# An edge phase of a graph network: three block slots, two steps ahead, batches written out

## What was changed

`a_low` and `a_high` get three slots, each with a PSUM bank of its own for the turned block and for the sum; the banks come from the column products, which now have one bank for each half of the edges instead of two. `turn`, `high_part` and `low_part` run two steps ahead of `multiply`, and past the end of a batch into the next. The weight is multiplied into `hot_b` (8 wide) on GpSimd instead of into `hot_a` (13 wide) on VectorE; `hot_a` becomes bf16. Columns are made at steps 0 and 1 of three instead of 1 and 2. All 25 batches are written out. The validity mask is made in place in `rowwise`.

```diff
...
+    DEEP, AHEAD = 3, 2
...
-        a_low = sb("a_low", [P, 2, 2, 2, P], F32R)
+        a_low = sb("a_low", [P, DEEP, 2, 2, P], F32R)
...
-        valid = sb("valid", [P, 2, SLOTS])
...
-        hot_a = sb("hot_a", [P, P, A_WAYS])
+        hot_a = sb("hot_a", [P, P, A_WAYS], BF16)
...
-        a_high = sb("a_high", [P, 2, 2, 2, P], F32R)
+        a_high = sb("a_high", [P, DEEP, 2, 2, P], F32R)
...
-        xb, yb = bank[0:2], bank[2:4]
-        ab = bank[4:6]
-        ob = bank[6:8]
+        xb, yb = bank[0], bank[1]
+        ab = bank[2:5]
+        ob = bank[5:8]
...
+        hot_b_made = sem("d_b_one_hots_made")
...
+
+        def slot_of(k):
+            return 1 if k == STEPS - 1 else k % DEEP
+
+        def freed(g, k):
+
+            return g * STEPS + (-3, 0, -1)[k] if k < DEEP else g * STEPS + k - (1 if k == STEPS - 1 else DEEP - 1)
+
+        def coming(g, s, k, ahead):
+            if k + AHEAD < STEPS:
+                return [(g, s, k + AHEAD)]
+            return [(g + 1, 1 - s, k + AHEAD - STEPS)] if ahead >= 1 else []
...
-        CUT_STEP, CONVERT_STEP, TURN_STEP = 9, 12, 15
-        HOT_B_STEP, HOT_A_STEP, WEIGH_STEP = 20, 21, 22
+        CUT_STEP, CONVERT_STEP, TURN_STEP = 8, 11, 14
+        HOT_B_STEP, HOT_A_STEP = 20, 21
...
-        def over_batches(eng, body):
-
-            body(0, 0, 0, 2)
-            body(1, 1, 0, 2)
-            with eng.Fori(1, BATCHES // 2 - 1) as i:
-                for s in range(2):
-                    body(i * 2 + s, s, i, 2)
-            for g in range(BATCHES // 2 * 2 - 2, BATCHES):
+        def over_batches(body):
+            for g in range(BATCHES):
...
-                for g in range(BATCHES):
+                def gather(g):
...
+                def weigh(g):
+                    pool.wait_ge(hot_b_made, g + 1)
+                    nc.gpsimd.tensor_tensor(hot_b[:, :, :], hot_b[:, :, :],
+                                            digits[:, g % 2, 3, :].unsqueeze(2).to_broadcast([P, P, B_WAYS]), ALU.mult
+                                            ).then_inc(hot_w_made, 1)
+                gather(0)
+                gather(1)
+                for g in range(BATCHES):
+                    weigh(g)
+                    if g + 2 < BATCHES:
+                        gather(g + 2)
+
...
-                    link(nc.vector.tensor_tensor(valid[:, :, :], runs[:, s, :, :, 1],
+                    valid = rowwise[:, 3, :].rearrange("p (r n) -> p r n", r=2)
+                    link(nc.vector.tensor_tensor(valid, runs[:, s, :, :, 1],
...
-                    nc.vector.tensor_tensor(rowwise[:, 3, :].rearrange("p (r n) -> p r n", r=2), valid[:, :, :],
-                                            runs[:, s, :, :, 2].bitcast(F32), ALU.mult).then_inc(weights_made, 1)
+                    link(nc.vector.tensor_tensor(found[:, :, :], found[:, :, :], valid, ALU.add))
+                    nc.vector.tensor_tensor(valid, valid, runs[:, s, :, :, 2].bitcast(F32), ALU.mult).then_inc(weights_made, 1)
...
-                    link(nc.vector.tensor_tensor(found[:, :, :], found[:, :, :], valid[:, :, :], ALU.add))
...
-                                            digits[:, s, 1, :].unsqueeze(2).to_broadcast([P, P, B_WAYS]), ALU.is_equal)
+                                            digits[:, s, 1, :].unsqueeze(2).to_broadcast([P, P, B_WAYS]), ALU.is_equal
+                                            ).then_inc(hot_b_made, 1)
...
-                def weigh(g, s):
-                    dve.wait_ge(hot_a_made, g + 1)
-                    nc.vector.tensor_tensor(hot_a[:, :, :], hot_a[:, :, :],
-                                            digits[:, s, 3, :].unsqueeze(2).to_broadcast([P, P, A_WAYS]), ALU.mult
-                                            ).then_inc(hot_w_made, 1)
-
...
+                    dve.wait_ge(hot_a_made, g + 1)
...
-                    n, w, slot = g * STEPS + k, srcs(k), (s + k) % 2
+                    n, w, slot = g * STEPS + k, srcs(k), slot_of(k)
...
-                    reached(dve, o_done, n - 1)
+                    reached(dve, o_done, freed(g, k))
...
-                    w, slot = srcs(k), (s + k) % 2
+                    w, slot = srcs(k), slot_of(k)
...
-                weigh(0, 0)
...
-                weigh(1, 1)
...
-                    low_part(g, s, 0)
...
-                        if k + 1 < STEPS:
-                            low_part(g, s, k + 1)
+                        for to in coming(g, s, k, ahead):
+                            low_part(*to)
...
-                            if k == WEIGH_STEP:
-                                weigh(g + 2, s)
...
-                over_batches(dve, body)
+                for k in range(AHEAD):
+                    low_part(0, 0, k)
+                over_batches(body)
...
-                    nc.scalar.copy(digits[:, s, :, :], xb[0][:, :].rearrange("p (f q) -> p f q", f=4)).then_inc(digits_kept, 1)
+                    reached(act, hot_w_made, g - 1)
+                    nc.scalar.copy(digits[:, s, :, :], xb[:, :].rearrange("p (f q) -> p f q", f=4)).then_inc(digits_kept, 1)
...
-                                              of[j % 2][:, 0:UNIT_I * HI].rearrange("p (i h) -> p h i", i=UNIT_I))
+                                              of[:, 0:UNIT_I * HI].rearrange("p (i h) -> p h i", i=UNIT_I))
...
-                    n, w, slot = g * STEPS + k, srcs(k), (s + k) % 2
+                    n, w, slot = g * STEPS + k, srcs(k), slot_of(k)
...
-                    reached(act, o_done, n - 1)
+                    reached(act, o_done, freed(g, k))
...
-                    high_part(g, s, 0)
...
-                        if k + 1 < STEPS:
-                            high_part(g, s, k + 1)
+                        for to in coming(g, s, k, ahead):
+                            high_part(*to)
...
-                        if ahead >= 1 and c < CHUNKS_IN and k % 3:
-                            keep_columns(g + 1, 1 - s, 2 * c + k % 3 - 1)
+                        if ahead >= 1 and c < CHUNKS_IN and k % 3 < 2:
+                            keep_columns(g + 1, 1 - s, 2 * c + k % 3)
...
-                over_batches(act, body)
+                for k in range(AHEAD):
+                    high_part(0, 0, k)
+                over_batches(body)
...
-                        last = nc.tensor.transpose(xb[0][:, f * P:(f + 1) * P], rowwise[:, f, :], ident[:, :])
+                        last = nc.tensor.transpose(xb[:, f * P:(f + 1) * P], rowwise[:, f, :], ident[:, :])
...
-                    reached(pe, a_kept, g * UNITS + j - 1)
+                    reached(pe, a_kept, g * UNITS + j)
...
-                                last = nc.tensor.matmul(to[j % 2][u * LO:(u + 1) * LO, i * HI:(i + 1) * HI],
+                                last = nc.tensor.matmul(to[u * LO:(u + 1) * LO, i * HI:(i + 1) * HI],
...
-                    n, w, slot = g * STEPS + k, srcs(k), (s + k) % 2
+                    w, slot = srcs(k), slot_of(k)
...
-                    reached(pe, low_made, n - 1)
+                    reached(pe, low_made, freed(g, k))
...
-                    n, w, slot = g * STEPS + k, srcs(k), (s + k) % 2
+                    n, w, slot = g * STEPS + k, srcs(k), slot_of(k)
...
-                    reached(pe, o_added, n - 1)
+                    reached(pe, o_added, freed(g, k))
...
-                        pe.wait_ge(a_kept, SECOND_TURN - 1)
+                        pe.wait_ge(a_kept, SECOND_TURN)
...
+                for k in range(AHEAD):
+                    turn(0, 0, k)
+
...
-                    turn(g, s, 0)
...
-                        if k + 1 < STEPS:
-                            turn(g, s, k + 1)
+                        for to in coming(g, s, k, ahead):
+                            turn(*to)
...
-                        if ahead >= 1 and c < CHUNKS_IN and k % 3:
-                            columns(g + 1, 2 * c + k % 3 - 1)
+                        if ahead >= 1 and c < CHUNKS_IN and k % 3 < 2:
+                            columns(g + 1, 2 * c + k % 3)
...
-                            pe.wait_ge(a_kept, (g + 1) * UNITS + 2 * (TURN_STEP // 3) - 1)
+                            pe.wait_ge(a_kept, (g + 1) * UNITS + 2 * (TURN_STEP // 3) + 2)
...
-                over_batches(pe, body)
+                over_batches(body)
```

## The computation

```python
xn = _layernorm(x, axis=-1)
# inside _L0_gnn_ref, mode 2
feature = feature - jnp.mean(feature, axis=0, keepdims=True)
std = jnp.std(feature, axis=0, ddof=1) + 0.0001
feature = feature / std
dst, src = (edge_index[0], edge_index[1])      # edge_index = jnp.stack([src, dst])
msg = edge_weight[:, None] * x[src]
support = jax.ops.segment_sum(msg, dst, num_segments=n)
output = support @ weight
return output + bias
...
x = x + _L0_gnn_ref(xn, edge_weight, ...) + _L0_mix_ref(xn[None], ...)[0]
x = x + _L0_ffn_ref(_layernorm(x, axis=-1)[None], ...)[0]
```

## Baseline

| | before |
|---|---|
| time, median of 3 (lowest, highest) | 2539.61 us (2538.53, 2542.07) |
| the profiled execution's own time | 2539.09 us |
| its span | 2537.4 us |
| TensorE busy | 2271.5 us (90%) |
| VectorE busy | 1975.6 us (78%) |
| ScalarE busy | 1057.3 us (42%) |
| GpSimd busy | 371.9 us (15%) |
| granted TensorE clock, mean | 0.939 |

### One profiled run, no edit

One profiled execution on the slowest core, in us unless ns is written; L12 is line 12 of the kernel. 1 busy time (PEld: TensorE's weight loads), 2 busy tenths in 40 slices (PEclk: granted clock), 3 DMA queues, 4 the chain that ended last, 5 costly groups with the idle time before them and its releaser, 6 DMA issues. The chain is left out here.

```text
span 2537.4 us, 67480 instructions
## 1 busy us (share of the span) xinstructions
PE 2271.5 (90%) x26460; PEld 2025.2 (80%) x26460; DVE 1975.6 (78%) x3235; ACT 1057.3 (42%) x2204; POOL 371.9 (15%) x396
## 2 busy tenths in 40 slices
PE   6999999999999999999999999999999985599882
PEld 3556679888888888889888888888888885599882
DVE  8766488888888888888888888888888867644455
ACT  4654324444333434344343334343444426355441
POOL 7260000000000000000000000000000004467332
PEclk9999999999999999999999999999999995599896
DMA  6112400111111111101111111111101403254555
GB/s 159 9 49 86 140 20 5 47 47 47 47 47 44 47 47 46 46 21 33 47 47 47 47 45 45 47 47 47 29 20 44 111 18 110 85 159 156 173 163 199
DMA packets 122106, 169.44 MB, mean 67 GB/s; under 512 B 10350, under 2 KB 97924, under 8 KB 121820
## 3 DMA queue, kind: packets, MB, share of 16 engines
q1 hardware_dynamic: 106044, 129.10, 17.9%
q0 software_dynamic: 15776, 36.02, 4.9%
HBM read 62.17 MB, written 102.90 MB: 65 GB/s over the span
## 5 line engine op out<-in xcount | busy, mean ns | idle before, releaser
L1024 PE MATMUL bank<-feat,a_high 128*128 128x256 f32 x4900 | 865.9, 301 | 70.9 <-DVE a_low L854 59.6
L1024 PEld LDWEIGHTS bank<-feat,a_high 128*128 128x128 f32 x4900 | 691.8, 197 | 96.8 <-DVE a_low L854 81.5
L854 DVE TENSOR_TENSOR a_low<-bank,a_high 128x512 fp32r<-128x512 f32 x625 | 420.3, 676 | 178.3 <-ACT a_high L953 174.4
L953 ACT CAST a_high<-bank 128x512 fp32r<-128x512 f32 x625 | 366.4, 590 | 342.0 <-PE bank L1011 341.9
L1024 PE MATMUL bank<-feat,a_low 128*128 128x256 f32 x2450 | 503.4, 288 | 0.0
L863 DVE TENSOR_TENSOR acc<-acc,bank 128x512 f32<-128x512 f32 x625 | 418.0, 669 | 64.9 <-PE bank L1024 60.6
L1024 PEld LDWEIGHTS bank<-feat,a_low 128*128 128x128 f32 x2450 | 391.1, 197 | 0.0
L845 DVE TENSOR_TENSOR hot_hi<-hot_a,hot_b 128x1664 f32<-128x1664 f32 x200 | 377.0, 1885 | 0.0
L999 PE MATMUL bank<-hot_hi,hot_lo 64*64 64x98 f32 x12800 | 361.7, 251 | 1.4 <-ACT digits L938 0.8
L945 ACT COPY a_more<-bank 128x392 f32<-128x392 f32 x416 | 181.9, 489 | 356.4 <-PE bank L999 356.4
L999 PEld LDWEIGHTS bank<-hot_hi,hot_lo 64*64 64x64 f32 x12800 | 285.0, 133 | 56.2 <-issue 5.4
(11 more groups left out here) (256 smaller groups left out, 2493.8 us busy)
## 6 DMA issues: line engine op xcount, KB each, us to landing
dispatched<-blank SPq DMA_DIRECT2D x26, 2080.0 KB, 12.6
rows<-dispatched SPq DMA_DIRECT2D x114, 130.0 KB
feat<-feat_rows SPq DMA_DIRECT2D x25, 512.0 KB, 4.4
feat_rows<-feat_out SPq DMA_DIRECT2D x24, 512.0 KB, 2.8
later_rows<-results SPq DMA_DIRECT2D x18, 640.0 KB, 6.0
out<-acc SPq DMA_DIRECT2D x9, 640.0 KB
acc<-in_x SPq DMA_DIRECT2D x2, 2048.0 KB, 18.5
later_rows<-in_w SPq DMA_DIRECT2D x16, 256.0 KB, 3.6
```

Of the source, the lines that this page charges most:

```text
L854: nc.vector.tensor_tensor(a_low[:, slot, :, 0:w, :].rearrange("p u t (e l) -> p (t e) u l", e=2), ab[slot][:, 0:w * 2 * P].rearrange("p (h ...
L953: nc.scalar.copy(a_high[:, slot, :, 0:w, :].rearrange("p u t (e l) -> p (t e) u l", e=2), ab[slot][:, 0:w * 2 * P].rearrange("p (h u l) -> ...
L1024: last = nc.tensor.matmul(ob[slot][:, t * D:(t + 1) * D], a[:, slot, u, t, :], feat[:, s, u, h, :], start=m == 0, stop=m == len(products) - 1)
```

## On the chip

Faster: a run takes 3.6% less time than it did.

The kernel after took 2448.22 us in the median of 3 runs (2445.73 to 2448.53), the kernel before 2539.61 us: a ratio of 0.9636, interval 0.9614 to 0.9657, faster by 91 us.

The account below looks back on a forecast made before the run. It took TensorE to set the edge phase's pace (busy 94%), VectorE close behind (86%), so only TensorE's idle time could be had. 50 (low part) + 18 (issue) + 10 (clock) = 78 us; 2539.6 - 78 = about 2461 us, range 2415 to 2500.

Parts of the forecast that it names:

- 68 us to waits that go: TensorE's waits in the edge phase: 50 us for VectorE's low part and 18 us of issue waits were to go.
- 50 of 57.5 us of waiting for the low part go: TensorE, 430 to 2090 us: three slots and splitting two steps ahead across batch ends take away 50 of 57.5 us.
- the single bank can be emptied within a step: Column bank: ScalarE's two copies of 489 ns were to fit within a step of about 2.9 us.
- The issue waits are the turn of the loop; half comes back in straight code: 18 us: TensorE's 36 us of issue waits, ascribed to the loop's turn: written out, half stays gained, 18 us.
- VectorE's relief earns the 50 us: VectorE before batch ends: losing hot_a's weighing, 43.4 us, about 1.9 us a batch, lets it keep up; 50 us, not more.
- The clock gives 10 us: TensorE's granted clock, 0.97 in the mean: part might come back with fewer gaps, 10 us.
- The rival, 5 us of issue waits a batch for new code (2560 us): Written-out code: 25 batches each pay 5 instead of 1.5 us, VectorE lifted little; about 2560 us; slower given 0.05.

## Looking back

### Why the prediction was right, and which of its terms were not

The forecast was 2461 us (2415 to 2500), faster by 78 us; measured were 2448 us, faster by 91. Direction and range held; the terms did not. It gave 68 us to waits that go, where 23 us went, and 10 us to the clock, where 44 us came back; that the two errors nearly cancelled was luck.

**The main cause, as the runs show it.** The change gains because turning and splitting the blocks of the adjacency matrix run further ahead of the product that uses them, in code whose loads are not held up. In written-out code with the new banks, slots and GpSimd multiply, but one step ahead and started anew in each batch, the kernel took 2528.6 us; with two steps ahead across the batch end it takes 2448.2 us: 80 us. Either way of running ahead suffices for most of it: two steps but a new start took 2446.7 us, one step but across the end took 2464.6 us. The batches written out are needed only as long as a 2 MB write starts at each batch end: the same new order in the loop took 2538.0 us, and 2458.4 us with that write sent 12 steps later. The shares therefore don't add up one by one: in the kernel before, writing out alone was worth 27 us (2515.0 us against 2542.1), in the new order 90. And the new column order, the banks, the third slot and GpSimd's multiply earn nothing by themselves: with all of them, written out but without running ahead, the 2528.6 us are about 14 us more than the 2515.0 us of the old order written out. From before to after the path is thus 27 us down, 14 up and 80 down. Which of them cost the 14 us was not taken apart.

**Where the 80 us lie.** The start-to-start distance of TensorE's column products (those that build the block for the next batch), from the last of a batch to the first of the next, is 10.59 us in the mean (9.6 to 10.9) with neither way and 8.82 us in the kernel after; from the first columns of a batch to its last it is 58.04 against 56.59 us. Over 24 batches that is 1.77 x 24 = 42 us and 1.45 x 24 = 35 us. Of the sum, 35 us are the clock: its share below full, times the time, adds up to 42 us from 400 to 1990 us with neither way and to 7 us in the kernel after. Among the columns, the distance over a step without columns is 4.89 us, against 4.73 us in the kernel after: at one of them VectorE makes the low part only after a hot_hi of 1.89 us and ends it 0.05 us before the product starts. At the batch end, too, TensorE waits for VectorE: between the end of hot_a and the first product of the next batch lie 7.05 us with neither way and 5.83 us with two steps and a new start, in all 23 batches. In the second case the low part of the last step but one is already made, and VectorE waits less for TensorE's sums (0.24 instead of 0.83 us at one end).

**"50 of 57.5 us of waiting for the low part go."** All of it went, but TensorE's idle time fell by only 23 us in all, since two new waits came that the prediction didn't have: 41.9 us for hot_hi in 23 waits and 23.8 us for the columns' copies in 24, one of each a batch. Columns now come at the first step of a batch, with hot_hi made only in the last step of the batch before; and the next batch's first block is turned two steps before the end, right behind the last columns. The prediction checked that the single bank can be emptied within a step, and it was, but it never asked who needs the last copy. With two steps and a new start in each batch instead, TensorE waited 2.5 us once a batch, and the time was the same (2446.7 us): the work ahead across the end traded one wait for two shorter ones.

**"The issue waits are the turn of the loop; half comes back in straight code: 18 us."** From 36 us they fell to 4.4. Half was given back because 6.3 us in three such waits, of up to 2.6 us, stood in code that was straight already. Those were not the fetching of code: the kernel before with nothing changed but its loop written out has 24 such waits (61.3 us), and 23 of them end 0.1 us after VectorE's first low part. They belonged to the new start, behind a hot_hi of 1.88 us. The term should have been larger. Nor were the 27.0 us of loop waits all that writing out is worth: in the old order it gave 27 us, while a wait of 2.6 us and 39 us of lowered clock stayed at the batch ends, in the new order 90 us.

**"VectorE's relief earns the 50 us."** Wrong. With all of the relief but without running ahead the kernel took 2528.6 us, against 2515.0 us of the kernel before written out, so the relief by itself earned nothing; with the multiply into the narrow hot_b back on VectorE the kernel took 2450.0 us, so its move to GpSimd earned nothing either. GpSimd's multiply of 1980 ns ran beside the making of hot_a and stretched it from 1882 to 2697 ns, so the move spared VectorE about 0.4 us a batch (1.22 less 0.82), and the whole change 1.1 us (1885 + 1885 ns before, 2697 after). Whether running ahead would gain as much with the old, wide multiply on VectorE was not run. The Trainium skill ("GPSIMD Engine Reference", section 1, Specifications) lists GpSimd's way to SBUF as shared with VectorE, in contention where VectorE has two inputs in SBUF; the comparison has two, and the two durations agree.

**"The clock gives 10 us."** A miss by more than four times: 44 us, nearly half of the gain. The trace of the kernel before had it: the clock of 0.97 in the mean is full clock with a fall to half speed behind nearly every batch end, 23 falls from 400 to 1990 us, of 3.4 us or, at seven turns of the loop, 6.8 us; the 4 us behind one wait of 2.51 us have a clock of 0.59. Read at the batch end instead of in the mean, it is 51 us to be had. The kernel after has 4 falls. They went with the gaps, but not by their length alone: with two steps and a new start there is a wait of 2.5 us at each end, yet only two of 23 have a fall behind them (5 us lowered, with one fall elsewhere); in the old order, written out, the wait is 2.6 us and all 23 have one (39 us). What tells the two apart stays open.

**The rival, 5 us of issue waits a batch for new code (2560 us).** It didn't come: the written-out code has 4.4 us of such waits in all. Its price didn't follow either: 3.5 us more in each of 25 batches is 88 us on top of 2539.6, or 2627 us, and 2560 needs 67 us of gain elsewhere, which is not "VectorE lifted little". The danger was in the loop. With the new order in the loop VectorE stood still for 3.7 and 5.5 us behind a turn, until 13 us after the 2 MB write was sent at the same batch end; with that write sent 12 steps later the same loop took 2458.4 instead of 2538.0 us. The DMA records show what moved: at each of nine turns an instruction queue loads packets of 8 KB, the second 6.0 to 6.9 us behind the first with the write under way and 2.4 to 2.7 us with it moved, and VectorE goes on 1.9 us or 1.7 us behind that second packet. So the code's load is held up by the write; that the queue is VectorE's is read from these times, as the records don't name the engine. The Trainium skill ("Runtime: NRT & Kernel Launch", section Instruction fetch mechanics) says that a taken branch whose target isn't in the small instruction memory forces a DMA fetch before execution goes on, while straight code is fetched ahead; the loads at the turns agree, and so do the 4.4 us of issue waits in the written-out code. In the kernel before, moving the write changed the time from 2541.3 to 2536.8 us only: its loop moved 2 packets over that queue from 650 to 1890 us, against 46 of the new order in the loop, and VectorE had no issue wait there (2.35 us behind a loop turn, for ScalarE).

### What to carry to other kernels

Where an engine waits at the end of each round, look at the granted clock just behind the wait and price both together; a mean clock of 0.97 hid 51 us here. Before moving work between steps, ask at the boundary who needs the last tile of the round and who makes the first one, not only whether the step has room. When features were changed together, undo them together as well: here undoing either of two cost 0 or 16 us, undoing both cost 80 us. And keep large writes away from the turn of a loop whose code has to be loaded again.

### What was new on the hardware

- A loop turn's cost depended on what DMA did at that moment: with a 2 MB write sent at the same batch end the loop cost 90 us over ten rounds, with the write moved 10 us. The second 8 KB load of instructions at the turn came 6.0 to 6.9 us behind the first, instead of 2.4 to 2.7 us.
- GpSimd's multiply of two SBUF tiles (1980 ns) stretched a VectorE comparison running beside it by 0.8 us, from 1882 to 2697 ns, when the comparison started 1.03 us behind it. Started 0.43 us behind it took 3294 ns, 1.57 us behind 2153 ns (one batch each), so it paid nearly all that was left of the multiply. The bf16 output had no part in it (1882 ns with bf16 and no multiply beside it, 1885 ns in f32).
- A wait labelled "issue" can be a wait for an engine: of 24 such waits of 2.6 us, 23 ended 0.1 us after the first of two subtractions shown as one group.
- The clock fell to half for 3.4 us behind all 23 batch-end waits of 2.6 us in one kernel, and behind two of 23 of 2.5 us in another.
